# The Mamba stage with overlapped chunks and batches, and a last stage with node-major trees and the next RWKV tile spread among them

### What does this kernel compute?

```python
x = x + mamba(gated(x, cond))                 # batch by batch, 512 tokens
x = x + moe(recurrence(x, cond))              # not touched
x = x + rwkv(recurrence2(x, cond))            # rwkv is in the last stage
x = x + trees(modulated(x, cond))             # last stage

# Mamba: z, xc, B, C, dt = x @ W_in.T ; xc = silu(conv4(xc)) ; dt = clip(softplus(dt))
# per chunk: decay = exp(cum_i - cum_j), causal, per head (8 heads, 64 wide)
#   y = ((C B^T) * decay) (xc*dt)  +  exp(cum) * C state ;  state = exp(total) * state + ...
# y = rmsnorm(y) * silu(z) ; out = y @ W_out.T

# RWKV: k, v, r = mixes of x[t], x[t-1] @ Wk, Wv, Wr ; three scans over time
#   (running max of k with decay w, decayed sum of exp, decayed sum of exp*v)
#   rwkv = wkv * sigmoid(r) ; out = rwkv @ Wo.T

# modulated: (x * ys) @ weight * d
# trees: 8 trees of 255 nodes, depth 7
logits = x @ W_in.T + b_in                    # (2048, 8 * 255)
decisions = logits > 0
current = 0                                   # walk from the root, one child a level
for d in range(7):
    current = (current - (2**d - 1)) * 2 + decisions[current] + 2**(d + 1) - 1
    dmap += one_hot(current)                  # 8 nodes reached in each tree
out = (silu(logits) * dmap) @ W_out.T
```

### Which lines change?

In Mamba, `Gd`, `xdt` and `xw` get two buffers, the result goes to two PSUM banks in turn, and the row sums to three. The decay of chunk c+2 and the preparation of its operands stand behind the result of chunk c. The z projection moves up between the conv's groups; the input of the next batch is scaled after chunk 0, and half of the next batch's x projection, conv and SiLU are issued inside this batch. In the last stage nodes stand on the partitions: one tree at a time, 127 inner nodes and 128 leaves, 512 tokens wide. The path mask is a bfloat16 product of the 0/1 decisions with a constant matrix of signs (`anb`), compared with a threshold (`thr`); no transposition is left. `over` goes: each RWKV buffer has its own place. RWKV of tile j+1 is issued in parts between the eight trees of tile j. GpSimd takes the multiplication of the old inputs and two products of RWKV, and builds the sign matrix. The loops over tiles are unrolled.

```diff
 # Mamba, TensorE
-            with pe.Fori(1, B + 1) as it:
-                pe.wait_ge(v_x1, KD * it)
-                pe.wait_ge(v_u, KD * it + KD)
-                for m in range(KI):
...
+            x_proj(0, 2 * KD)
+            with pe.Fori(1, B + 1) as it:
+                pe.wait_ge(v_x1, KD * it)
+                x_proj(1, KD * it + KD)
...
+                z_proj(0)
+                z_proj(1)
+                pe.wait_ge(v_la, it + 1)
...
+                z_proj(2)
+                rows(0)
+                z_proj(3)
...
+                turn_x(0)
+                rows(1)
+                turn_x(1)
                 for c in range(UN):
-                    if c + 1 < UN:
-                        rows(c + 1)
...
+                    if c >= 2:
+                        pe.wait_ge(v_y, UN * it + c - 1)
                     pe.wait_ge(v_G, UN * it + c + 1)
-                        last = mm_(ps[:, 5, h * HP:(h + 1) * HP], Gd[:, h], xdt[:, h], start=True, stop=True)
+                        last = mm_(ps[:, YBANK[c % 2], h * HP:(h + 1) * HP], Gd[:, c % 2, h], xdt[:, c % 2, h],
+                                   start=True, stop=True)
...
+                    if c + 2 < UN:
+                        rows(c + 2)
+                        turn_x(c + 2)
+                pe.wait_ge(v_L, NH * UN * it + NH * UN)
+                x_proj(0, KD * it + 2 * KD)
 # Mamba, VectorE
+                prepare(0)
+                decays(1)
+                prepare(1)
+                for c in range(UN):
+                    result(c)
+                    if c == 0:
+                        dve.wait_ge(p_z, KI * it + KI)
+                        scaled(uT, xTn, gate1n, bass.ds(it - 1, 1))
+                    if c + 2 < UN:
+                        decays(c + 2)
+                        prepare(c + 2)
...
+                taps(it + 1, 0)
+                silu_x(it + 1, 0)
 # last stage, TensorE
-                    for n in range(4):
-                        for k in range(KD):
-                            last = mm_(ps[:, n, 0:WC], y2[:, k, t * P:(t + 1) * P], winF[:, k, n * WC:(n + 1) * WC],
...
-                            last = nc.tensor.transpose(ps[0:r, 4 + hf % 2, b * P:(b + 1) * P],
-                                                       LMf[:, wb * P:wb * P + r], ident[:])
...
-                    for m in range(KD):
-                        for wb in range(WT):
-                            r = P if wb < WT - 1 else WL
-                            last = mm_(ps[:, 6 + m, tk], woutF[0:r, wb, m * P:(m + 1) * P], AT[0:r, wb],
...
+            def logits(j, t):
+                g = PAR * j + t
+                if t == 0:
+                    pe.wait_ge(f_y2, KD * (j + 1))
+                for h in (1, 0):
+                    wait(pe, f_S, 2 * (g - 1) + 2 - h)
+                    if h == 0:
+                        wait(pe, f_D, g)
+                    for k in range(KD):
+                        last = mm_(ps[0:HALF[h], h], winF[:, k, half(t, h)], y2[j % 2][:, k], start=k == 0, stop=k == KD - 1)
+                    last.then_inc(f_L, 1)
+
+            def paths(g):
+                pe.wait_ge(f_D, g + 1)
+                for h in (1, 0):
+                    wait(pe, f_M, 2 * (g - 1) + 2 - h)
+                    mm_(ps[0:HALF[h], 2 + h], anb[0:INNER, h * P:h * P + HALF[h]], dec[g % 2][0:INNER], start=True,
+                        stop=True).then_inc(f_C, 1)
+
+            def down_(j, t):
...
+                for h in range(2):
+                    for m in range(KD):
+                        last = mm_(ps[:, 6 + m], woutF[0:HALF[h], 2 * t + h, m * P:(m + 1) * P], hid[g % 3][0:HALF[h], h],
...
+            for a in range(3):
+                project(0, a)
+            mixed(0)
+            modulated(0)
+            pe.wait_ge(f_thr, 3)
+            for j in range(NT):
+                for u in range(PAR + 2):
+                    if u < PAR:
+                        logits(j, u)
+                    if 1 <= u <= PAR:
+                        paths(PAR * j + u - 1)
+                    if j + 1 < NT and u < 3:
+                        project(j + 1, u)
+                    if u >= 2:
+                        down_(j, u - 2)
+                    if j + 1 < NT and u == PAR:
+                        mixed(j + 1)
+                    if j + 1 < NT and u == PAR + 1:
+                        modulated(j + 1)
 # last stage, VectorE
-                    tt(Lf.rearrange("p (c n) -> p c n", c=4), ps[:, 0:4, 0:WC], bF, ALU.add).then_inc(f_L, 1)
...
-                    for l in range(DEPTH):
...
-                    tt(LMf, Lf, Mf, ALU.mult).then_inc(f_LM, 1)
...
-                    stt(LMf, Sf, 1.0, LMf, ALU.add, ALU.mult).then_inc(f_A, 1)
...
+                ts(dec[g % 2][0:INNER], ps[0:INNER, 0], bF[0:INNER, t:t + 1], 0.0, ALU.add, ALU.is_gt).then_inc(f_D, 1)
...
+                    stt(hid[g % 3][0:n, h], ps[0:n, 2 + h], thr[0:n, h:h + 1], hid[g % 3][0:n, h], ALU.is_ge,
+                        ALU.mult).then_inc(f_M, 1)
...
+                    if u == 4:
+                        sums(r, kp, bS)
+                    if u == 5:
+                        sums(r, ev, sS)
+                        numer(r)
+                    if u == 6:
+                        joined(r)
+                        inverse(r, 0)
+                    if u == 7:
+                        inverse(r, 1)
+                        ratio(r)
+                    if u == PAR:
+                        third(r)
+                        if r + 1 < NT:
+                            mix(r + 1, 0)
+                        fourth(r)
 # last stage, ScalarE
-                    fn(Sf, Lf, ACT.Tanh, scale=0.5).then_inc(f_t, 1)
...
+                    fn(hid[g % 3][0:n, h], ps[0:n, h], ACT.Silu, bias=bF[0:n, PAR * h + t:PAR * h + t + 1]).then_inc(f_S, 1)
```

More of the change, by code:

```diff
@@ L30 @@
 UN = T // P
+XM = ((2, 3), (0, 1))
+ROWB, YBANK = (2, 3, 0), (5, 1)
 OFF_X, OFF_B, OFF_C, OFF_DT = DI, 2 * DI, 2 * DI + NS, 2 * DI + 2 * NS
@@ L103, in build @@
         cT = sb("cT", [P, KD, B])
-        gate1 = sb("gate1", [P, KD, B])
+        gates1 = sb("gates1", [P, KD * B + 1])
+        gate1, gate1n = (gates1[:, z:z + KD * B].rearrange("p (k b) -> p k b", k=KD) for z in range(2))
         hA = sb("hA", [P, KD, SL, B])
@@ L269, in build, with half @@
             sem(n) for n in ("r_set", "r_w2", "r_m1", "r_m2", "r_ys", "r_om", "r_y", "r_pre"))
[L270 to L275, removed]
+        r_tmp, r_xf, r_kvr, r_kv, r_p, r_kp, r_pd, r_e, r_d, r_er, r_ev, r_s, r_mm, r_q, r_e1, r_qs, r_num, r_rw, r_o, r_x3 = (
+            sem(n) for n in ("r_tmp", "r_xf", "r_kvr", "r_kv", "r_p", "r_kp", "r_pd", "r_e", "r_d", "r_er", "r_ev",
+                             "r_s", "r_mm", "r_q", "r_e1", "r_qs", "r_num", "r_rw", "r_o", "r_x3"))
+        f_anc, f_thr, f_xs, f_c2, f_y2, f_L, f_S, f_D, f_C, f_M, f_dn, f_fin = (
+            sem(n) for n in ("f_anc", "f_thr", "f_xs", "f_c2", "f_y2", "f_L", "f_S", "f_D", "f_C", "f_M", "f_dn", "f_fin"))
+        def half(t, h):
+            return slice(t * NODES + h * INNER, t * NODES + h * INNER + HALF[h])
         def kp_(ap):
@@ L352, in _ @@
             sp.dma_start(winF, kp_(d["fWinT"])).then_inc(d_p2, 16)
[L353 to L357, removed]
+            tree = d["fWoutT"].rearrange("(t n) m -> n t m", n=NODES)
+            for h in range(2):
+                sp.dma_start(woutF[0:HALF[h], h::2], tree[h * INNER:h * INNER + HALF[h]]).then_inc(d_p2, 16)
+                sp.dma_start(bF[0:HALF[h], h * PAR:(h + 1) * PAR], d["fb"][h * INNER:h * INNER + HALF[h]]).then_inc(d_p2, 16)
+            for j in range(NT):
                 for k in range(KD):
-                    sp.dma_start(out[k * P:(k + 1) * P, bass.ds((j - 1) * TT, TT)], fin[:, k]).then_inc(d_out, 16)
-            sp.wait_ge(d_out, 16 * KD * (NT + 1))
+                    sp.wait_ge(f_fin, KD * j + k + 1)
+                    sp.dma_start(out[k * P:(k + 1) * P, j * TT:(j + 1) * TT], fin[:, k]).then_inc(d_out, 16)
+            sp.wait_ge(d_out, 16 * KD * NT)
         @block.gpsimd
         def _(pool):
-            prime(pool, [(d_out, 16 * KD)])
             nc.gpsimd.memset(ident[:], 0.0).then_inc(c_set, 1)
@@ L446, in _, with olds, carried @@
             slot(NSLOT, a=False)
+            pool.wait_ge(M_x2, NSLOT)
+            pool.wait_ge(B_ring, T + 1)
+            pool.wait_ge(r_om, 1)
+            pool.sem_inc(go, 1)
+            def olds(r, a):
+                wait(pool, r_kvr, 3 * KD * (r - 1) + KD * (a + 1))
+                for k in range(KD):
+                    nc.gpsimd.tensor_scalar(xf[KD * a + k], hBall[:, k, r * TT:(r + 1) * TT], om[:, a, k:k + 1], None,
+                                            ALU.mult).then_inc(r_tmp, 1)
+            def carried(r):
+                wait(pool, r_e1, (KD + 1) * (r + 1))
+                wait(pool, r_s, 2 * KD * B * (r + 1))
+                wait(pool, r_num, 6 * r)
+                pool.sem_inc(go, 1)
```

(323 more changed lines are left out.)

345 lines of the change are left out of this document (142 added, 203 removed).

### What does the profiler show before the change?

One profiled execution on the slowest core, in us unless ns is written; L12 is line 12 of the kernel. 1 busy time (PEld: TensorE's weight loads), 2 busy tenths in 40 slices (PEclk: granted clock), 3 DMA queues, 4 the chain that ended last, 5 costly groups with the idle time before them and its releaser, 6 DMA issues.

```text
span 3348.7 us, 130371 instructions
## 1 busy us (share of the span) xinstructions
PE 2908.6 (87%) x49200; PEld 2610.3 (78%) x49200; DVE 2037.2 (61%) x10414; ACT 1130.9 (34%) x5347; POOL 305.9 (9%) x1164
## 2 busy tenths in 40 slices
PE   6777669999999999999999999999999974857757
PEld 4444469999999998999999999999999962525435
DVE  5555546574756647475674846557484656776756
ACT  2222124352534425253342524335252422212111
POOL 2000001110111111011110101111010100000000
PEclk9787767859587685967768586776958675978879
DMA  2000330000000000000000000000000020000000
GB/s 90 0 0 0 99 110 4 3 6 3 5 4 3 5 2 6 3 4 4 3 5 2 5 3 4 4 3 5 3 5 3 4 80 1 1 6 6 0 6 6
DMA packets 26085, 42.24 MB, mean 13 GB/s; under 512 B 7887, under 2 KB 18375, under 8 KB 25159
## 3 DMA queue, kind: packets, MB, share of 16 engines
q1 hardware_dynamic: 25415, 33.46, 3.0%
HBM read 31.36 MB, written 2.10 MB: 10 GB/s over the span
## 4 chain that ended last, share of the span: by engine, by line
PE 80%; DVE 12%; issue 4%; ACT 2%; DVEq 0%; DMA 0%; POOL 0%; SPq 0%; ACTq 0%; POOLq 0%
PE ps L613 32%; PE ps L672 20%; PE ps L684 9%; PE ps L784 3%; PE ps L583 3%; PE ps L760 2%; PE ps L546 1%; PE ps L477 1%; PE ps L566 1%; PE ps L777 1%; DVE arena L1436 1%; PE ps L742 1%; PE ps L645 1%; DVE arena L1420 1%; PE ps L748 1%
## 5 line engine op out<-in xcount | busy, mean ns | idle before, releaser
L613 PE MATMUL ps<-hfA,wA 128*128 128x4 bf16 (+2 forms) x18432 | 589.0, 170 | 73.6 <-DVE hfA L1121 38.2
L613 PE MATMUL ps<-hfB,wB 128*128 128x4 bf16 (+2 forms) x18432 | 596.4, 170 | 56.4 <-DVE hfB L1182 33.3
L613 PEld LDWEIGHTS ps<-hfA,wA 128*128 128x128 bf16 x18432 | 539.8, 104 | 107.8 <-DVE hfA L1121 33.3
L613 PEld LDWEIGHTS ps<-hfB,wB 128*128 128x128 bf16 x18432 | 548.1, 104 | 79.8 <-DVE hfB L1182 27.5
L1242 DVE TENSOR_TENSOR sgM<-sgM,ps 128x256 f32<-128x256 f32 x352 | 148.4, 422 | 594.5 <-ACT sgM L873 594.5
L672 PE MATMUL ps<-hA,arena 128*128 128x128 f32 x3392 | 472.2, 290 | 0.0
L672 PEld LDWEIGHTS ps<-hA,arena 128*128 128x128 f32 x3392 | 442.2, 206 | 0.0
L873 ACT ACTIVATE sgM<-ps 128x256 f32<-128x256 f32 x352 | 135.3, 384 | 797.9 <-PE ps L672 797.9
L684 PE MATMUL ps<-hE,arena 128*128 128x128 f32 x2816 | 372.1, 275 | 0.0
L684 PEld LDWEIGHTS ps<-hE,arena 128*128 128x128 f32 x2816 | 342.7, 192 | 0.0
L1080 DVE TENSOR_REDUCE smB<-ps 128x8 f32<-128x32 f32 x1536 | 289.5, 188 | 51.7 <-PE ps L613 32.8
(11 more groups left out here) (250 smaller groups left out, 3845.6 us busy)
## 6 DMA issues: line engine op xcount, KB each, us to landing
arena<-in_rg SPq DMA_DIRECT2D x7, 640.0 KB, 7.6
arena<-in_ru SPq DMA_DIRECT2D x7, 640.0 KB, 8.0
arena<-in_rd SPq DMA_DIRECT2D x7, 640.0 KB, 8.4
arena<-in_xT SPq DMA_DIRECT2D x2, 1024.0 KB, 6.5
outT<-arena SPq DMA_DIRECT2D x8, 256.0 KB, 2.7
arena<-in_fWinT SPq DMA_DIRECT2D x1, 2040.0 KB, 9.4
arena<-in_fWoutT SPq DMA_DIRECT2D x1, 1920.0 KB, 13.1
arena<-in_WinT SPq DMA_DIRECT2D x1, 1160.0 KB, 9.4
```

What stands on the lines that cost most here:

```text
L613: last = mm_(y[:, m - lo, q, 0:parts], w3[:, part, k, cols[m] * P:(cols[m] + 1) * P], h3[:, 0:parts, k], start=part == 2 and m == lo and k ...
```

### What were the times without the change?

| what | value |
|---|---|
| median of 3 runs | 3356.12 us |
| the profiled execution's own time | 3350.41 us |
| span of the profile | 3348.7 us |
| mean granted TensorE clock | 0.756 of full speed |
| TensorE matmul, busy | 2908.6 us (87%) |
| VectorE, busy | 2037.2 us (61%) |
| ScalarE, busy | 1130.9 us (34%) |
| GpSimd, busy | 305.9 us (9%) |

### Did it help?

The kernel now needs 8.2% less time.

| | before | after |
|---|---|---|
| median of 4 runs | 3354.22 us | 3079.73 us |
| lowest to highest | 3351.23 to 3356.49 us | 3075.58 to 3081.43 us |
| span of the profile | 3348.7 us | 3076.2 us |
| mean granted TensorE clock | 0.756 | 0.770 |
| TensorE, busy | 2908.6 us (87%) | 2831.1 us (92%) |

The ratio of the times is 0.918, with a 95% interval of 0.9164 to 0.9196: 274.5 us less. The forecast was 3145 us with a range of 3090 to 3205, so the kernel is faster, as forecast, but by more than the range allowed.

What follows compares the result with a forecast made beforehand. TensorE was taken to lead in the last stage's tiles and set Mamba's floor; 3356 us less 173 (last stage) and 50 (Mamba) gave 3133, or 3145 us with half of some overlap lost; range 3090 to 3205 us.

Steps and rivals of the forecast that it cites:

- TensorE's 68 us are the floor: Mamba: the work stays the same, so TensorE's busy time of 68 us limits how short a batch can get.
- 80 to 82 us a batch, 50 us less in all: Mamba: a batch falls from 93.5 us to 80 to 82 us, saving 50 us over the stage.
- The tile's length: Last stage: a tile carrying the next tile's RWKV takes some 87 us, three such tiles counted.
- some 75 us a tile at full clock: Last stage: TensorE's tree products (55 and 3.4 us), RWKV (20) and modulation (17) in one tile.
- The clock of 0.95: Last stage: granted TensorE clock assumed for a tile, in reaching some 87 us.
- about 8 us: Last stage, seam of two tiles: VectorE's sums and TensorE's two squares still take turns for this long.
- The last tile: End of the last stage: trees alone, with no RWKV to carry, take 66 us.
- The head: Start of the last stage: the first RWKV stays exposed and takes 60 us.
- The stage before: Last stage of the old kernel: taken as 560 us, against 387 us forecast after the change.
- The rival: Dense float32 work gets only 1.2 GHz: last stage 640 us, Mamba's gain lost, 3435 us; chance of slower 0.02.
- The margin: Whole kernel: half of some overlap is lost, moving the forecast from 3133 to 3145 us.
- estimate of a quarter: Last stage trees: each of 16 bfloat16 products costs a quarter of a float32 one, 3.4 us together.

### Why was the prediction wrong?

The kernel became faster, as forecast, and in both stages because TensorE and VectorE take turns far less. But 275 us went where 211 us were forecast, against a time before of 3356. The forecast was 3145 us and the measured time is 3079.7. What failed are sizes, nearly all on one side, and one assumption under them: that TensorE's busy time and its waits are fixed costs.

**The main cause of the measured outcome.** TensorE stands idle for far less of both changed stages, and its clock is higher. In the last stage a tile, from one start of y2 (the input of the trees' logits) to the next, went from 137 us with TensorE busy 94 us at a clock of 0.84 to 78.3 us, busy 76.5 us at a clock of 1.00. Of the 59 us less, 41 are idle time and 17 are busy time; how much of the busy time went with the transpositions, which are gone, and how much with the clock was not separated. In Mamba a batch went from 93.5 us with 67.9 us busy at 0.80 to about 70 us with 62 to 64 us busy at 0.88 to 0.90, with the same instructions: 18 us less idle, 5 less busy. The stages gave 195.4 and 75.6 us of the span's 272.5.

**The step that failed: "TensorE's 68 us are the floor" in Mamba, "80 to 82 us a batch, 50 us less in all".** The forecast took the busy time of a batch as a floor and put 13 us of waiting on top. A batch takes 71.4, 69.5 and 70.3 us, and Mamba gave 75.6 us, 25.6 more than forecast. Two things were wrong. The first is the floor. The 67.9 us were busy time at a granted clock of 0.80 (a mixture of stretches at 1.2 and at 2.4 GHz), and it was no constant of the work: once the idle time fell from 25.6 to 7.4 us, the clock was 0.88 to 0.90 and the same 272 instructions were busy 62 to 64 us. The last transpositions of a batch show how: before, they ran at 0.50 behind 4.6 us of idle TensorE and were busy 3.9 us; with half of the next batch's projection in that stretch the clock rose from 0.50 to 1.00 ahead of them, and they were busy 2.3 us. In all, the lower busy time makes some 5 us of the 10.6 us by which a batch is shorter than the 81 us forecast. The other 6 us are waits: 13 us were forecast and 7.4 are left. The waits that the new order removes were counted too low: the wait for the masked scores fell by 8.6 us a batch (10.5 to 1.9), that for `la` (the logarithm of the decay, which the chunks' sums start from) by 4.5, that ahead of the last transpositions by 3.8. Together they fell by 17 us, and 1.7 us ahead of the chunks' transpositions are new. Which part of the change brought which was not isolated.

**The tile's length, forecast 87 us, measured 78.3.** The count of products, "some 75 us a tile at full clock", was right to within 2 us: busy 76.5 us. The clock of 0.95 that was put on it was 1.00, worth 4 us. The step that failed is the wait at the seam of two tiles, where VectorE's sums and TensorE's two square products were to take turns for "about 8 us": TensorE is idle for under 2 us of a whole tile. VectorE's chain ahead of the first square takes 8.6 us, but TensorE does the second products of two trees in that time, and those of a third tree between the two squares, while VectorE makes the sums. That a chain has 8 us of VectorE in it does not make the engine beside it idle for 8 us. Three tiles make 26 us. The Trainium skill (TensorE: Matmul & The Clock Gate, section What's actually happening) says that the default state of the clock is throttled and that activity releases the throttle; the traces of these stages agree, with 0.63 in the head of the last stage (busy 26.7 of 72.6 us) and 1.00 in its tiles (76.5 of 78.3 us). A high busy share alone did not bring the full clock, however: in the recurrent parts between the two stages, which the change leaves alone, TensorE is busy 2246 of 2378 us after, mostly with small bfloat16 products, at a mean clock of 0.73.

**The last tile, which has trees alone, was forecast at 66 us and measured 64.2.** It was counted by the same price of a product, and the term was right to 2 us.

**The head, forecast 60 us, measured 71.5.** It was taken as the first RWKV alone, as it stood before. Before, 64.4 us pass from the recurrence's end to the first y2; afterwards 7.1 us more, though VectorE has less to do. This is the one term that went the other way. The chain of waits after (start us, us, what) shows why:

```profile
2707.81 5.06 POOL wAx L460 x3
2712.88 4.62 POOL wBx L460 x3
...
2721.93 0.84 POOL arena L491
2722.91 0.98 PE ps L863 x4
```

GpSimd multiplies the first tile's old inputs (9.7 us for six, where VectorE took 2.5 us before) and then takes 5.2 us more to build the sign matrix. TensorE has the threshold product L863, which needs that matrix, ahead of its first projection, and so waits 13.1 us for both. From the recurrence's end to the first projection 18.1 us pass, before 10.5: 7.6 us more, about what the head lost. From there to y2 it takes 53.4 us and took 53.9. The sign matrix depends on nothing that the stage computes, so it could be built earlier; what that would give, no run shows. The forecast counted the moved work as work taken from VectorE and did not ask where it would be waited for. In the tiles TensorE waits for none of it.

**The stage before** was taken as 560 us, which is what is left from 2790 us of the profile on, and the head of 60 us was counted from there too. The recurrence ends at 2782.9 us, and 565.8 us are left.

**The rival**, that dense float32 work would be granted only 1.2 GHz (3435 us), fell: the clock is 1.00 in all three dense tiles, which the trees' stretch in the kernel before, at 0.92, already pointed to.

**The margin**, 12 us "with half of some overlap lost", was not needed; nor did the forecast give a reason for its size. The sum by the differences: 12 us of margin, 25.6 in Mamba, 22.4 in the last stage (26 from the tiles, 2 from the last, 6 from the beginning, less 11.5 in the head), 1.5 in the middle, and 4 us between medians and spans make the 65 us missed.

### What carries over to other kernels?

A busy time of TensorE that stands at a granted clock below 1 need not be a floor for a kernel that idles less: work it out from the time of one instruction at full clock as well. Here 94 us at 0.84 became 76.5 us at 1.00, part of it less work; in Mamba 67.9 at 0.80 became 62 to 64 at 0.88 to 0.90 for equal work. Look for the long idle stretch and price what runs behind it at either clock. An idle gap in a pipelined stage is the chain through the other engine less what TensorE has queued beside it, and not the chain itself. When work goes to a slower engine, look at the first pass, where nothing hides it: 9.7 us for 2.5 us here.

### What did the runs show of the hardware?

A product with 128 weights and 512 columns in float32 takes two instructions of 0.43 us each at full clock, for hundreds of them in a row, with no fall of the clock: three tiles of 78 us each at 1.00. In bfloat16 a product of 512 columns is one instruction of 0.215 us (two take 0.43 us in the chain). So the forecast's estimate of a quarter of the float32 product held.

GpSimd's multiplication of 128 x 512 float32 by a scalar of each partition takes between 1.56 and 3.59 us; VectorE took 0.48 us for the same operation before. In the head VectorE's operations take longer as well, while GpSimd is at work (line, engine, operation, count, busy us, mean ns, idle before):

```profile
L1548 DVE SCALAR_TENSOR_TENSOR wBx<-hBall,arena,wBx 128x512 f32<-128x512 f32 x3 | 3.1, 1032 | 1.1 <-POOL wBx L460 1.1
L1597 DVE TENSOR_TENSOR arena<-arena 128x1024 f32<-128x1024 f32 x1 | 3.0, 3006 | 1.9 <-POOL arena L469 1.9
```

The first took 0.747 us before, and its median over the stage after is 0.75 us; the second, a sum of 128 x 1024, took 1.22 us before; in the tiles after, where it also meets GpSimd at work, it takes 1.82 us. Both read two operands from SBUF while GpSimd had operations of its own in progress. The Trainium skill (SBUF — State Buffer, section SBUF: two separate sides) says that a VectorE operation with two SBUF inputs and a GpSimd operation that reads SBUF take a shared pair of ports as an exclusive lock, so that one blocks the other. The 1.8 us more of the second fit that: GpSimd's operation began 0.08 us ahead of it and ended 1.9 us into it. The first took 1.17 us where it began right behind the start of a GpSimd operation of 1.56 us, 0.43 us more than alone; that is less than a full wait for it. No run here took GpSimd away to see.
